# Sixteen-head attention and eight-expert block on one core: chunk work reordered, tail work on VectorE, 71 expert steps

### Which function is being tuned?

```python
h = _layernorm(x) * (1 + ca) + sa          # ca, sa, ga, cb, sb, gb: rows for each batch, from L0_c and L0_wmod
# attention: q, k, v = h @ W.T + b in 16 heads
mask = (j >= i - 128) & (j < i + 128)
scores = where(mask, q @ k.T, 0.0) * D ** -0.5   # a masked score is 0 and still counts in the softmax
x = x + ga * (softmax(scores) @ v)
h = _layernorm(x) * (1 + cb) + sb
gate = softmax(h @ w_gate.T); top_k(gate, 2)
y[e] = gelu(h @ W1[e] + b1[e]) @ W2[e] + b2[e]
x = x + gb * (sum of the two chosen experts' y, each times its gate)
```

### What does the change do?

- Steps: `STEPS` is 71 instead of 72.
- Chunk order: the x load of chunk T+3 is issued in slot 1 instead of slot 4, the value load of T+1 in slot 3 instead of 4, the query read in slot 4 instead of 5. VectorE's `layer_offset` moves from behind the first maximum of slot 0 to behind its last; ScalarE's `normalise` moves one slot later. `batch_stats` moves behind the last maximum of its slot and `batch_mean` to the next slot. The store of `x_mid` moves one slot later.
- Last batches: where `G >= GROUPS`, `head_sums`, `row_terms` and `result` run on VectorE instead of GpSimd, and the scatters on GpSimd are placed anew. The rows of the last two batches lie in spare buffers (`token_rows`), and `row_i` has four places instead of two.
- Final inputs: the 16 loads of `fin_x` are issued two behind each of tiles 4 to 11 instead of all between tiles 3 and 4.

The bodies of `head_sums`, `row_terms` and `result` were inline in GpSimd's `slot` before; the removed lines are cut here.

```diff
-STEPS = -(-(TOPK * TOK + NE * (TR - 1)) // (4 * TR)) * 4
+STEPS = TOPK * TOK // TR + NE - 1
...
 DVE_SILU, DVE_WEIGHTS, DVE_COLUMNS, DVE_MOD, DVE_ROWS, DVE_LATE = 4, 10, 14, 16, 22, 24
...
-    bodies = STEPS // SU
+    bodies = -(-STEPS // SU)
...
-        row_i = sb("row_i", [P, 2, NBLK, TOPK], I32)
+        row_i = sb("row_i", [P, RING, NBLK, TOPK], I32)
...
+        spare_rows = [t[:, 0:TOPK * NBLK * ROW].rearrange("p (e k w) -> p e k w", e=TOPK, k=NBLK) for t in (
+            x_in[:, :, :, :].rearrange("p n a e -> p (n a e)"), compact[:, :, :, :, :].rearrange("p n c g r -> p (n c g r)"))]
+
+        def token_rows(B):
+            return h2_rows[:, B % 2, :, :, :] if B < NB - 2 else spare_rows[B - NB + 2]
...
+        def head_sums(eng, B):
+            eng.wait_ge(s_mkcp, B + 1)
+            eng.wait_ge(s_e, B + 1)
+            for k in range(NBLK):
+                e_k = e_shift[:, B % 2, :].rearrange("p (n k) -> p k n", k=NBLK)[:, k, :]
+                eng.tensor_tensor(o_tmp[:, k, :, :], o_mask[:, B % 2, k, :, :],
+                                  e_k.unsqueeze(2).broadcast_to([P, H, NV]), ALU.mult).then_inc(s_f1, 1)
+            eng.wait_ge(s_f1, NBLK * (B + 1))
+            eng.wait_ge(s_tocp, GB * (B + 1))
+            rows = o_rows[:, B % 2, :, :, :].rearrange("p k h v -> p (k h v)")
+            eng.tensor_tensor(rows, rows, o_tmp[:, :, :, :].rearrange("p k h v -> p (k h v)"), ALU.add).then_inc(s_f2, 1)
+
+        def row_terms(eng, B):
+            eng.wait_ge(s_n2, NBLK * (B + 1))
+            eng.wait_ge(s_cs, 16 * (B + 1))
+            eng.tensor_tensor(h2f[:, :, :], h2f[:, :, :], cs_all[:, 1, :].unsqueeze(1).broadcast_to([P, NBLK, E]),
+                              ALU.mult).then_inc(s_m2, 1)
+            eng.wait_ge(s_m2, B + 1)
+            if B < NB - 2:
+                after(eng, s_sc, 16 * NBLK * TOPK * (B - 1))
+            eng.tensor_tensor(token_rows(B)[:, 0, :, 0:E], h2f[:, :, :],
+                              cs_all[:, 0, :].unsqueeze(1).broadcast_to([P, NBLK, E]), ALU.add).then_inc(s_h2, 1)
+            after(eng, s_id, 2 * B)
+            eng.tensor_copy(token_rows(B)[:, :, :, E], token_id[:, :, :]).then_inc(s_id, 1)
+            eng.wait_ge(s_id, 2 * B + 1)
+            eng.tensor_scalar(token_id[:, :, :], token_id[:, :, :], float(TOPK * S), None, ALU.add).then_inc(s_id, 1)
+
+        def result(eng, B):
+            b = B % 2
+            eng.wait_ge(s_den, B + 1)
+            rd = rden[:, b, :, :].rearrange("p k h -> p (k h)")
+            after(eng, s_fin, B)
+            after(eng, s_h2, B)
+            eng.tensor_tensor(o_att[:, :, :].rearrange("p k (h d) -> p (k h) d", d=D),
+                              o_rows[:, b, :, :, 0:D].rearrange("p k h d -> p (k h) d"),
+                              rd.unsqueeze(2).broadcast_to([P, NBLK * H, D]), ALU.mult).then_inc(s_f3, 1)
+            eng.wait_ge(s_f3, B + 1)
+            eng.wait_ge(s_xr[b], 32 * (B // 2 + 1))
+            eng.tensor_tensor(o_att[:, :, :], o_att[:, :, :],
+                              ga_all[:, b, :].unsqueeze(1).broadcast_to([P, NBLK, E]), ALU.mult).then_inc(s_f4, 1)
+            eng.wait_ge(s_f4, B + 1)
+            after(eng, s_st[b], 16 * (B // 2))
+            eng.tensor_tensor(x_new[:, b, :, :], o_att[:, :, :], x_res[:, b, :, :], ALU.add).then_inc(s_fin, 1)
+
...
                 if first and s == 0:
                     store_v(1)
...
                 if soon and s == 2:
                     write_image(T + 1, 0)
+                if soon and s == 3:
+                    load_v(T + 1, 1 - par)
                 if soon and s == 4:
                     write_image(T + 1, 1)
...
-                    load_v(T + 1, 1 - par)
-                if soon and s == 5:
                     read_queries(T + 1, 1 - par)
                 if ahead and s == 5:
...
                 if ahead and s == 6:
                     write_flat(T + 2, 0)
                 if ahead and s == 7:
@@ -551,6 +602,9 @@
...
+                    apart(sp, s_fin, B + 1)
+                    sp.dma_start(rows_of(x_mid_tok, B).rearrange("b p k e -> p (b k) e"),
+                                 x_new[:, B_par(g), :, :]).then_inc(s_st[B_par(g)], 16)
                     apart(sp, s_h2, B)
                     sp.dma_start(cs_all[:, :, :], rows_of(mod_rows, B)[:, 3:5, :].broadcast_to([P, 2, E])).then_inc(s_cs, 16)
...
-                    if live(B - 2, NB):
-                        apart(sp, s_fin, B - 1)
-                        sp.dma_start(rows_of(x_mid_tok, B - 2).rearrange("b p k e -> p (b k) e"),
-                                     x_new[:, B_par(g), :, :]).then_inc(s_st[B_par(g)], 16)
...
-            for t in range(CHUNKS):
-                sp.dma_start(fin_x[:, t, :, :], x_mid_wide[t]).then_inc(s_fx, 16)
             sp.wait_ge(s_pv, GROUPS)
             for half in range(2):
                 for u in range(SU):
                     tile_load(1 + half, u)
+                    for t in range(2 * (SU * half + u), 2 * (SU * half + u) + 2):
+                        sp.dma_start(fin_x[:, t, :, :], x_mid_wide[t]).then_inc(s_fx, 16)
...
+            for u in range(STEPS % SU):
+                tile_load(STEPS // SU, u)
             for q in range(2):
-                sp.wait_ge(s_ysc[q], 16 * NBLK * STEPS // 2)
+                sp.wait_ge(s_ysc[q], 16 * NBLK * ((STEPS + 1 - q) // 2))
...
+            def scatter_rows(B, k):
+                apart(pool, s_row, B + 1)
+                apart(pool, s_gate, B + 1)
+                apart(pool, s_dup, B + 1)
+                apart(pool, s_id, 2 * B + 1)
+                for e in range(TOPK):
+                    pool.indirect_dma_start(x_expert[:, :], bass.IndirectOffsetOnAxis(ap=row_i[:, B % RING, k, e:e + 1], axis=0),
+                                            token_rows(B)[:, e, k, :], None).then_inc(s_sc, 16)
...
-                if g % GB in (1, 2) and live(GB * it + g // GB - 4, NB):
-
...
-                    k = g % GB - 1
-                    for e in range(TOPK):
-                        pool.indirect_dma_start(x_expert[:, :], bass.IndirectOffsetOnAxis(ap=row_i[:, b, k, e:e + 1], axis=0),
-                                                h2_rows[:, b, e, k, :], None).then_inc(s_sc, 16)
-                if g % GB == 3 and live(GB * it + g // GB - 1, NB):
...
+                B, j = GB * it + g // GB, g % GB
+                if G < GROUPS and j in (1, 2) and live(B - 4, NB):
+                    scatter_rows(B - 4, j - 1)
+                if G == GROUPS:
+                    scatter_rows(B - 4, 0)
+                if GROUPS <= G and j == 3 and live(B - 4, NB - 1):
+                    for k in range(1 if B == NB else 0, NBLK):
+                        scatter_rows(B - 4, k)
+                if j == 3 and B - 4 == NB - 2:
                     for k in range(NBLK):
-                        e_k = e_shift[:, b, :].rearrange("p (n k) -> p k n", k=NBLK)[:, k, :]
-                        pool.tensor_tensor(o_tmp[:, k, :, :], o_mask[:, b, k, :, :],
...
-                if g % GB == 3 and live(GB * it + g // GB - 2, NB):
...
-                if g % GB == 0 and live(GB * it + g // GB - 2, NB):
...
+                        scatter_rows(NB - 1, k)
+                if G < GROUPS:
+                    if j == 3 and live(B - 1, NB):
+                        head_sums(pool, B - 1)
+                    if j == 3 and live(B - 2, NB):
+                        row_terms(pool, B - 2)
+                    if j == 0 and live(B - 2, NB):
+                        result(pool, B - 2)
...
                     maxima(0)
+                if j == 2 and live(B - 2, NB):
+                    batch_mean(B - 2)
...
-                    rows_i(B - 4, b)
-                    gates(B - 4, b)
+                    rows_i(B - 4, (B - 4) % RING)
+                    gates(B - 4)
...
-                if ahead and not first and s == 0:
-                    layer_offset(T + 2)
+                if j == 3 and G >= GROUPS and live(B - 1, NB):
+                    head_sums(dve, B - 1)
...
-                if j == 1 and live(B - 2, NB):
-                    batch_stats(B - 2, b)
                 if j == 0 and live(B - 2, NB):
                     dve.wait_ge(s_f2, B - 1)
                     dve.reciprocal(rden[:, b, :, :].rearrange("p k h -> p (k h)"),
                                    o_rows[:, b, :, :, D].rearrange("p k h -> p (k h)")).then_inc(s_den, 1)
+                    if G >= GROUPS:
+                        result(dve, B - 2)
                 if live(G, GROUPS):
...
-                if first and s == 1:
-                    layer_offset(2)
+                if ahead and s == (1 if first else 0):
+                    layer_offset(T + 2)
...
                 if farther and s == 6:
                     layer_mean(T + 3)
                 if j == 1 and live(B - 2, NB):
-                    batch_mean(B - 2)
+                    batch_stats(B - 2, b)
+                if j == 3 and G >= GROUPS and live(B - 2, NB):
```

(39 more changed lines are left out.)

### What did one profiled run look like?

The page is one execution under the profiler, slowest core; times in us unless marked ns, Lnnn a source line. Parts: engine busy times, 40 slices in busy tenths (PEclk is TensorE's granted clock), DMA queues, the critical chain, the costliest instruction groups (busy, mean ns, idle before and its releaser), DMA issues.

```text
span 1183.6 us, 26492 instructions
## 1 busy us (share of the span) xinstructions
PE 1016.0 (86%) x7939; PEld 789.9 (67%) x7939; DVE 719.8 (61%) x2383; ACT 688.6 (58%) x1715; POOL 716.0 (60%) x991
## 2 busy tenths in 40 slices
PE   4388798898989988989889899992489999999967
PEld 2366576676666766767667677771379988888942
DVE  3356576776676767757767677762645555555525
ACT  3167575676766766767767677772235555555510
POOL 9125376686766866767768677777335555555530
PEclk9589898999988989989999999996689999999989
DMA  3779765747567466475674675511532222222238
GB/s 88 163 166 243 159 126 138 142 129 146 122 152 145 121 120 148 135 152 110 158 149 126 121 151 151 90 37 36 183 99 66 68 71 65 69 69 65 62 127 322
DMA packets 334587, 147.72 MB, mean 125 GB/s; under 512 B 212650, under 2 KB 298228, under 8 KB 334484
## 3 DMA queue, kind: packets, MB, share of 16 engines
q1 hardware_dynamic: 323284, 124.24, 46.7%
q0 software_dynamic: 8704, 17.97, 4.5%
q10 hardware_dynamic: 2496, 4.23, 0.9%
HBM read 81.06 MB, written 65.26 MB: 124 GB/s over the span
## 4 chain that ended last, share of the span: by engine, by line
POOL 39%; issue 30%; DMA 12%; PE 8%; DVE 4%; SPq 3%; ACT 1%; DVEq 1%; POOLq 1%; ACTq 0%
POOL x_expert L724 10%; DMA y_token<-y_out,dest 7%; POOL probs L704 7%; POOL probs L702 5%; POOL o_tmp L734 2%; POOL rstd L638 2%; POOL h2f L769 2%; POOL h_rows L750 2%; POOL x_res L773 2%; POOL h2f L746 2%; PE pO L1567 2%; DMA fin_y<-y_token 2%; POOL h2f L764 2%; POOL y_token L786 1%; ACT y_out L1313 1%
## 5 line engine op out<-in xcount | busy, mean ns | idle before, releaser
L786 POOL DMA_INDIRECT y_token<-y_out,dest x144 | 155.1, 1077 | 146.3 <-issue 78.5
L993 DVE TENSOR_REDUCE row_max<-pS1a 128x2 f32<-128x512 f32 x256 | 174.7, 682 | 69.3 <-PE pS1a L1402 68.7
L702 POOL TENSOR_SCALAR_AFFINE_SELECT probs<-probs 128x512 f32<-128x512 f32 x128 | 92.7, 724 | 203.4 <-ACT probs L1233 202.2
L993 DVE TENSOR_REDUCE row_max<-pS1b 128x2 f32<-128x512 f32 x256 | 174.1, 680 | 47.7 <-PE pS1b L1402 46.8
L1399 PE MATMUL pS1a<-k_diag,q_pack 128*128 128x256 f32 x512 | 135.7, 348 | 62.5 <-DVE row_max L993 45.0
L1233 ACT ACTIVATE probs<-pS2a 128x512 f32<-128x512 f32 x256 | 153.4, 599 | 54.9 <-PE pS2a L1414 50.4
L1233 ACT ACTIVATE probs<-pS2b 128x512 f32<-128x512 f32 x256 | 155.0, 606 | 30.5 <-PE pS2b L1414 30.2
L1399 PEld LDWEIGHTS pS1a<-k_diag,q_pack 128*128 128x128 f32 x512 | 82.4, 200 | 115.6 <-DVE row_max L993 59.4
L724 POOL DMA_INDIRECT x_expert<-h_rows,row_i x128 | 131.7, 1029 | 35.5 <-issue 35.5
L1567 PEld LDWEIGHTS pO<-w_ring,hidT 128*128 128x128 f32 x1152 | 138.8, 195 | 19.0 <-issue 17.7
L1567 PE MATMUL pO<-w_ring,hidT 128*128 128x128 f32 x1152 | 146.5, 281 | 4.9 <-DVE y_sum L1149 4.9
(11 more groups left out here) (219 smaller groups left out, 2169.4 us busy)
## 6 DMA issues: line engine op xcount, KB each, us to landing
images<-high SPq DMA_DIRECT2D x64, 256.0 KB, 2.3
k_diag<-images SPq DMA_DIRECT2D x64, 192.0 KB
q_pack<-images SPq DMA_DIRECT2D x64, 192.0 KB
xs<-x_expert SPq DMA_DIRECT2D x72, 130.0 KB, 2.4
flats<-flat SPq DMA_DIRECT2D x32, 256.0 KB, 6.2
compact<-flats SPq DMA_DIRECT2D x128, 64.0 KB, 2.8
images<-low SPq DMA_DIRECT2D x32, 256.0 KB, 2.1
fin_y<-y_token SPq DMA_DIRECT2D x16, 512.0 KB, 5.5
```

The lines of the kernel that those rows point to most:

```text
L702: pool.affine_select(out=pr[:, :, P:2 * P], in_=pr[:, :, P:2 * P], compare_op=ALU.is_ge, fill=0.0, base=0, pattern=[[0, HG], [-1, P]], cha ...
L786: pool.indirect_dma_start(y_token[:, :], bass.IndirectOffsetOnAxis(ap=dest[:, (u - 1) % SU, k:k + 1], axis=0), y_out[:, (u - 1) % 2, k, :] ...
L993: dve.tensor_reduce(row_max[:, g % 2, h, :], pS1[h % 2][:, :].rearrange("p (k j) -> p k j", k=NBLK), AX_X, ALU.max).then_inc(s_red, 1)
```

### How long did it take before?

| | |
|---|---|
| time, median of 3 runs | 1180.42 us (1175.41 to 1184.22) |
| profiled execution, time | 1185.57 us |
| profiled execution, span | 1183.6 us |
| mean granted TensorE clock | 0.937 |
| busy: PE, DVE, ACT, POOL | 1016.0, 719.8, 688.6, 716.0 us |
| moved by DMA | 147.72 MB, mean 125 GB/s |

### Did it help?

Change in run time: -6.1%.

The changed kernel takes 1108.05 us (median of 4 runs, 1106.69 to 1111.1) against 1181.55 us (4 runs, 1175.41 to 1184.22) for the kernel before. The ratio is 0.9388 with a 95% interval of 0.9346 to 0.9431, so the change takes 73.5 us off. The profiled execution took 1111.1 us and has a span of 1109.0 us. The mean granted clock rose from 0.937 to 0.956.

The account below looks back on a forecast made before the run. The prediction took TensorE to bound the attention stage, held up once a chunk by VectorE. Terms of 54, 13, 8, 3 and 4 us make 82 us, less 10 us for new waits: 1108 us, range 1080 to 1142.

Parts of the forecast that it names:

- The main cause: Attention stage: VectorE, in program order, waits for x rows, then TensorE for row maxima; issuing the x load earlier removes this.
- The size of the x wait, clock included: Attention stage: TensorE's 17.6 us in 6 chunks, part of 54 us over thirteen chunks, plus 13 us from the granted clock.
- The offset term: Attention stage: VectorE waits for GpSimd's rstd, TensorE behind it 7.4 us in 6 chunks; 16 us, within the 54 us.
- The 10 us taken off for new waits: New waits, as SyncE's queue is in order and chunks get closer, take 10 us back from the gain.
- The tail: Behind the last group GpSimd is the chain; moving last batches' work to VectorE and spare buffers save 8 us.
- The expert stage: Interleaving the final-input loads that delay the fifth tile gives perhaps 3 us; one expert step fewer gives 4 us.
- The way to the other side: Attention stage: the earlier value load delays every chunk's keys 6 us, 90 us in all, about 1190 us; slower 0.03.

### Why was the prediction right, and where its steps missed?

The forecast was 1108 us, and 1108.05 us was measured. Against the span the forecast took too little for the attention stage (57 us, 60.0 measured) and the expert stage (7 us, 11.3 measured) and too much for the tail between them (8 us, 3.7 measured). Each is 3 to 4.3 us off, and they cancel in part. That the forecast came within 0.1 us of the median is luck, so the steps are judged one by one.

**The main cause: right.** The change is faster because the x rows of a later chunk are loaded three groups (slots) earlier. The forecast said that VectorE, working in program order, waits once a chunk for x rows whose load SyncE issues too late, and that TensorE then has no row maxima to go on with. In the trace of before VectorE waited 53.1 us in 13 times for those rows; after, never. The change put back in this one line cost 57 us: 1167.26 us, ratio 0.987 against 0.9388. The same line alone in the kernel before brought 43 us: 1139.74 us, against 1182.75 us. The load was late because SyncE's program had the image, key and value transfers ahead of it: it was issued at 464.59 us in the chunk looked at, VectorE was ready at 466.6 us, and the rows came at 470.4 us. Up to 455.54 us SyncE had waited 5.5 us to store an image that VectorE had not finished, and then took 8.6 us to issue the key reads and value loads. The Trainium skill ("DMA: Bandwidth & Descriptors", section "Anatomy of one DMA — SWDGE (gpsimd) path") says that waits for semaphores are made by the issuing sequencer before it dispatches; the trace agrees for SyncE's queue, where the value and x loads, which did not need that image, went out only after those 5.5 us.

**The size of the x wait, clock included: about right, a little small.** TensorE's idle time for it was 17.6 / 6 = 2.9 us a chunk, 38 us in thirteen, and the forecast added 13 us for the clock, 51 us together. The slot with the wait shrank from 9.56 to 5.19 us, 4.4 us a chunk, and the attention stage with the load put back is 55.9 us longer. The rest of the 4.4 us, about 1.4 us a chunk where the forecast had 1, goes with the clock. The granted clock in the middle of the stage rose from 0.96 to 1.00: at 11 of the 13 idle gaps it had fallen to 0.50, the lower of its two levels (1.2 of 2.4 GHz), and in the chunk looked at 16 products took 1.94 instead of 1.07 us. At the two shortest gaps, 2.35 and 2.32 us, it stayed at 1.00, and the slot lost 2.6 us there, hardly more than the gap. The Trainium skill ("TensorE: Matmul & The Clock Gate", section "HAM oscillation — how this bites in real kernels") describes this same pattern of a wait that comes back with every tile and a slow start behind each; this trace agrees for those 11 gaps of 13.

**The offset term: mis-sized, three times too large.** VectorE's `layer_offset` waits for GpSimd's `rstd`, and the forecast took what TensorE waits behind it in full, 1.2 us a chunk, 16 us. With the order of VectorE and ScalarE put back that wait of TensorE returned in full, but the attention stage grew by 5.1 us only and a chunk from 42.6 to about 43.0 us. The new order trades one wait for another: TensorE waits 1.1 us a chunk for `nshift` instead, one slot later, in every kernel with the new order and hardly at all in those with the old.

**The 10 us taken off for new waits: the sum fits, the place was not named.** The forecast gave this term for SyncE's queue and for chunks that get closer, without a row. The largest new wait is the one for `nshift`, and it is much the same time as the 11 us that the offset term had too much, so the two may not be counted twice. Chunks 1 and 2 gained 2.9 and 0.5 us instead of the 5 us of the others, 6 to 7 us less in all. ScalarE waits 5.5 and 5.6 us there for the compact key and query reads; in the traces of two kernels with the same code in these chunks it waits 3.5 and 3.9 us, and 4.5 and 2.9 us. What delays these reads is not shown: the loads of the expert weights are issued up to 133 us, and chunk 2 begins at 144 us.

**The tail: right in kind, twice too large.** 8 us were forecast for moving the last batches' work to VectorE and for the spare buffers; the stretch shrank by 3.7 us, and with this part put back the time did not move beyond what the runs can tell (1110.69 us, ratio 0.9386 against 0.9388). That GpSimd was busy 14.79 us from 800 to 820 us in the kernel before said how much it works, not how much a move saves. The chain of waits shows what stayed (start, us, what), first the end of the table of tiles and SyncE's next issue in the kernel before, then the changed kernel:

```profile
839.43 0.20 DVE table L1105
839.78 0.48 SPq L586
```

```profile
744.09 4.87 issue
...
754.59 0.31 DVE o_tmp L421
...
758.27 0.43 DVE x_res L458
...
768.16 0.19 DVE place L919
...
768.67 0.96 POOL x_expert L749
...
775.32 2.35 DMA x_expert<-compact,row_i
777.76 0.48 SPq L636
```

From the last group to the last head sums it takes 20.1 us, 1.2 us longer than before, since the last groups must still run out. From there to the last prefix count it takes 13.4 instead of 18.5 us: this is where VectorE helps. Behind it SyncE waits 9.8 us more, for GpSimd's last scatters, where it waited 9.3 us before, for VectorE's table of tiles. The end of one chain was handed to the other, and the two are close: the table takes 9.1 us from the last prefix count in both kernels and is ready at 777.1 us in the changed one, 0.7 us before SyncE goes on. The work itself became faster: `h2f<-h2f,ga_all` takes 0.42 us on VectorE and took 0.73 us on GpSimd. The Trainium skill ("GPSIMD Engine Reference", section "4.1 Engine selection") puts GpSimd at about half of VectorE's speed for operations of two inputs; this trace has 0.73 / 0.42 = 1.7.

**The expert stage: undersized.** 3 us for the interleaved final loads and 4 us for one step fewer were forecast; the stage from the first to the last tile is 11.3 us shorter. With the loads in one block again it was 4.3 us longer (5.3 us by the ratio of the times). One undisturbed step is 3.7 us, close to the 4 us forecast. Of the 3.3 us left, 3.0 lie in one step: with the loads in one block, tile 10 comes 8.4 us after tile 9 in the kernel before and 5.4 us with the rest of the change. VectorE, and TensorE behind it, wait there for scatters to `y_token`. No run isolates why.

**The way to the other side did not come.** The forecast feared that the earlier value load would make the keys late for every chunk. Slot 0, where a chunk begins, takes 4.83 us in chunks 3 to 12, less than the 5.09 us before. Only in chunks 1 and 2 it grew, from 6.47 and 6.01 to 10.49 and 11.79 us.

### What carries over to other kernels?

Look for the engine that works in order and waits for a transfer ahead of work that the busiest engine needs, then read when that transfer was issued and what its queue did before. Here one line in the queue's program was worth 43 us alone and 57 us among the other moves. A wait's row is no measure of what its removal brings: a row of 1.2 us a chunk brought 0.5 us, because another wait took its place, and a row of 2.9 us a chunk brought 4.4 us, because the clock had fallen at it. A tail that is moved to a faster engine is worth only the distance to the next chain, so read the second chain too.

### What did the runs show of the hardware?

- An idle gap of 3.17 us on TensorE was followed by a granted clock of 0.50 from 474 to 477 us; the three microseconds after that stood at 0.98. The clock fell to 0.50 at 11 of the 13 such gaps of that trace. Over 300 us it was 0.96 with six such gaps, 0.95 with the load put back, and 1.00 in each kernel that issued the load early.
- The x rows took nearly 6 us to land when issued behind the key and value reads (median of all 16 loads 5.9 us) and 3.2 us when issued in slot 1. So the early issue also made the same 256 KB faster. With the value load early and the x load behind the key reads it was issued in 0.40 us and took 6.7 to 8.9 us to land.
- The two loads of values into `v_slot`, 128 KB each, held SyncE's queue for 6.42 us in the chunk looked at before, where they stand behind the key reads, and for 3.58 us in a chunk of the changed kernel, where they stand ahead of them. From chunk 3 on it was 6 to 7.3 us in the one and 3.1 to 4.3 us in the other. Before, the x load stood behind them and took 2.90 us to issue; in slot 1, at 532 us, it took 0.62 us.
